# VectorE takes over the normalising step of Flow's layer norms, and two routers' steps move by one chunk

### What does this kernel compute?

```python
def _layernorm(x, axis=-1, eps=1e-05):
    m = jnp.mean(x, axis=axis, keepdims=True)
    v = jnp.var(x, axis=axis, keepdims=True)
    return (x - m) / jnp.sqrt(v + eps)

x = x + _L0_attn_ref(_layernorm(x), ...)   # state space, before Flow
x = x + _L0_ffn_ref(_layernorm(x), ...)    # 64 experts, best 8, gated
x = x + _L1_attn_ref(_layernorm(x), ...)   # softmax attention on features
x = x + _L1_ffn_ref(_layernorm(x), ...)    # 8 experts, best 2, relu squared
x = x + _L2_attn_ref(_layernorm(x), ...)   # linear attention and a convolution
x = x + _L2_ffn_ref(_layernorm(x), ...)    # 4 experts by steps ("steps"), relu
x = x + _L3_attn_ref(_layernorm(x), ...)   # a scan over time
x = x + _L3_ffn_ref(_layernorm(x), ...)    # 8 experts in a zone of the router ("zone"), gated
```

### What was edited?

`normalize` goes from ScalarE to VectorE. ScalarE's form was `rstd * x + shift`, for which GpSimd multiplied mean by rstd and turned the sign; VectorE's form is `(x - mean) * rstd`, so GpSimd's two operations, the tile `shift` and their semaphores go. In every norm GpSimd's rstd stands half a chunk earlier, at offset 3.5 after the norm's base in place of 4, and normalize at 4.4 in place of 5; the transposes stay at 6. The moments of a norm now wait until the norm before it is normalised. In the zone route the affinities, distances and both choice steps stand one chunk earlier, in the step route affinities and choice one chunk later, except for the first group; the transposes of the weights stay at 42 and 45.

```diff
+        if (kind, l, g) == ("att", 2, 0) and 39 <= off <= 42:
+            off -= 1
...
-    return {"pe": ((at + 1, "y_turn"), (at + 6, "x_turn")), "act": ((at + 5, "normalize"), (at + 7, "hi")),
-            "dve": ((at + 2, "add"), (at + 3, "moments"), (at + 8, "lo")), "pool": ((at + 4, "rstd"),), "sp": ()}
+    return {"pe": ((at + 1, "y_turn"), (at + 6, "x_turn")), "act": ((at + 7, "hi"),),
+            "dve": ((at + 2, "add"), (at + 3, "moments"), (at + 4.4, "normalize"), (at + 8, "lo")), "pool": ((at + 3.5, "rstd"),), "sp": ()}
...
     2: joined(post_steps(25.5), {
...
-               (38, "affinities"), (45, "weights")),
-        "act": ((13, "exponentials"), (17, "copies"), (25.5, "y"), (39, "affinities"), (46, "weights")),
-        "dve": ((14, "features"), (15, "sums"), (19, "state"), (23, "divide"), (40, "choose_0"), (41, "choose")),
+               (39, "affinities"), (45, "weights")),
+        "act": ((13, "exponentials"), (17, "copies"), (25.5, "y"), (40, "affinities"), (46, "weights")),
+        "dve": ((14, "features"), (15, "sums"), (19, "state"), (23, "divide"), (41, "choose_0"), (42, "choose")),
...
     3: joined(post_steps(24.5), {
-        "pe": ((12, "project"), (13, "receptance"), (35, "affinities"), (42, "weights")),
-        "act": ((13, "values"), (16, "exponentials"), (17, "receptance"), (36, "affinities"), (38, "distances"),
+        "pe": ((12, "project"), (13, "receptance"), (34, "affinities"), (42, "weights")),
+        "act": ((13, "values"), (16, "exponentials"), (17, "receptance"), (35, "affinities"), (37, "distances"),
                 (43, "weights")),
         "dve": ((13, "peaks"), (14, "arguments"), (14.5, "receptance"), (18, "den"), (19, "num"), (21, "quotient_0"),
-                (22, "quotient_1"), (37, "choose_0"), (39.5, "choose")),
+                (22, "quotient_1"), (36, "choose_0"), (38.5, "choose")),
...
-                def normalize(kind, l, g):
-                    n = plan.norm[kind, l, g]
-                    act.wait_ge(ev["shift"], n + 1)
-                    if n:
-                        act.wait_ge(ev["xn_turned"], n)
-                    for j in range(GT):
-                        last = act.activation(k.xn[:, j, :], x_tile(g, j), ACT.Identity,
-                                              scale=k.rstd[:, j:j + 1], bias=shift[:, j:j + 1])
-                    last.then_inc(ev["xn"], 1)
...
+                def normalize(kind, l, g):
+                    n = plan.norm[kind, l, g]
+                    dve.wait_ge(ev["rstd"], n + 1)
+                    if n:
+                        dve.wait_ge(ev["xn_turned"], n)
+                    for j in range(GT):
+                        last = dve.tensor_scalar(k.xn[:, j, :], x_tile(g, j), k.moments[:, j, 0:1], k.rstd[:, j:j + 1],
+                                                 ALU.subtract, ALU.mult)
+                    last.then_inc(ev["xn"], 1)
...
                     n = plan.norm[kind, l, g]
                     dve.wait_ge(ev["stats"], n + 1)
                     if n:
-                        dve.wait_ge(ev["shift"], n)
+                        dve.wait_ge(ev["xn"], n)
...
                         .then_inc(ev["rstd"], 1)
-                    pool.wait_ge(ev["rstd"], n + 1)
-                    pool.tensor_tensor(shift[:, :], k.moments[:, :, 0], k.rstd[:, :], ALU.mult).then_inc(ev["product"], 1)
-                    pool.wait_ge(ev["product"], n + 1)
-                    pool.tensor_tensor(shift[:, :], shift[:, :], minus[:, 0:1].to_broadcast([P, GT]), ALU.mult)\
-                        .then_inc(ev["shift"], 1)
```

More of the change, by code:

```diff
@@ L807, in flow @@
         top, total, inv = sb("top", [P, GB, 2]), sb("total", [P, GB, 2]), sb("inv", [P, GB, 2])
-        shift, minus = sb("shift", [P, GT]), sb("minus", [P, 1])
         aff, sel, w, rank = (sb(n, [P, GT, E]) for n in ("affinity", "selected", "weights", "rank"))
@@ L852, in flow @@
         ev = events(k, "flow", "padded hi_split lo_split g_done u_done r_done square weighted relu_weighted fused t_done a_done ahi_done alo_done down_done "
-                    "y y_ready y_turned x_done stats moments var rstd product shift xn xn_turned hi lo minus stored "
+                    "y y_ready y_turned x_done stats moments var rstd xn xn_turned hi lo stored "
                     "shell_psum v_psum shell_done vT_done proj_done v_turned r2_done r_len_done q_done v_done proj_used ang_link "
@@ L1422, in step @@
                         y(kind, l, g)
-                    elif name == "normalize":
-                        normalize(kind, l, g)
                     elif name == "hi":
@@ L1791, in step @@
                         moments(kind, l, g)
+                    elif name == "normalize":
+                        normalize(kind, l, g)
                     elif name == "lo":
@@ L1819, in _ @@
                     link.then(pool.memset(part[64:, 2, C - 1, :].bitcast(F32), 0.0))
-                pool.memset(minus[:, :], -1.0).then_inc(ev["minus"], 1)
-                pool.wait_ge(ev["minus"], 1)
                 def rstd(kind, l, g):
```

### What did one profiled run look like?

The page is one execution under the profiler, slowest core; times in us unless marked ns, Lnnn a source line. Parts: engine busy times, 40 slices in busy tenths (PEclk is TensorE's granted clock), DMA queues, the critical chain, the costliest instruction groups (busy, mean ns, idle before and its releaser), DMA issues.

```text
span 1857.8 us, 25249 instructions
## 1 busy us (share of the span) xinstructions
PE 1649.1 (89%) x7956; PEld 1254.2 (68%) x7956; DVE 1214.2 (65%) x2874; ACT 954.0 (51%) x1854; POOL 639.9 (34%) x706
## 2 busy tenths in 40 slices
PE   6989997699999999999999888989889888888899
PEld 6979987477776767676767655666556555555565
DVE  5552446686768686867677857765357677777865
ACT  3612414566565656565655646565535555553532
POOL 2940302355554545454545432321002222211100
PEclk9989977799999999999999989999899999999999
DMA  5002001495423333333334462231000111112232
GB/s 89 1 2 25 1 6 39 126 207 130 100 94 92 92 91 94 89 97 89 98 87 120 125 167 69 71 85 35 18 18 24 29 29 29 46 35 73 86 103 92
DMA packets 131637, 134.83 MB, mean 73 GB/s; under 512 B 57106, under 2 KB 75794, under 8 KB 131506
## 3 DMA queue, kind: packets, MB, share of 16 engines
q1 hardware_dynamic: 121360, 132.29, 27.3%
q10 hardware_dynamic: 10146, 0.94, 0.5%
HBM read 127.87 MB, written 5.31 MB: 72 GB/s over the span
## 4 chain that ended last, share of the span: by engine, by line
PE 41%; DVE 19%; ACT 11%; issue 8%; POOL 3%; DMA 1%; SPq 1%; DVEq 0%; ACTq 0%; POOLq 0%
PE ypsum L1197 4%; PE flow_G L100 4%; PE flow_G L102 4%; PE flow_G L101 4%; DVE flow_a L1766 2%; DVE flow_a L1772 2%; PE flow_U L100 2%; DVE flow_phi L1550 2%; PE flow_U L102 2%; PE flow_U L101 2%; POOL flow_alo L1870 2%; PE ypsum L1178 2%; PE flow_U L1178 2%; ACT flow_ahi L1227 1%; PE flow_side L100 1%
## 5 line engine op out<-in xcount | busy, mean ns | idle before, releaser
L1870 POOL TENSOR_TENSOR flow_alo<-flow_a,flow_ahi 128x512 fp32r<-128x512 f32 x264 | 341.6, 1294 | 338.1 <-ACT flow_ahi L1227 337.6
L100 PE MATMUL flow_G<-xn_hi,flow_hi 128*128 128x512 f32 x520 | 280.7, 540 | 39.2 <-DVE flow_a L1766 20.7
L1766 DVE TENSOR_TENSOR flow_a<-flow_G,flow_mask 128x512 f32<-128x512 f32 x256 | 175.8, 687 | 162.2 <-ACT flow_G L1403 138.4
L1403 ACT ACTIVATE flow_G<-flow_G 128x512 f32<-128x512 f32 x256 | 149.0, 582 | 140.6 <-PE flow_G L102 140.0
L1772 DVE TENSOR_TENSOR flow_a<-flow_U,flow_a 128x512 f32<-128x512 f32 x296 | 204.6, 691 | 9.9
L101 PE MATMUL flow_G<-xn_lo,flow_hi 128*128 128x512 f32 x520 | 210.7, 405 | 0.0
L102 PE MATMUL flow_G<-xn_hi,flow_lo 128*128 128x512 f32 x520 | 210.2, 404 | 0.0
L1227 ACT ACTIVATE flow_ahi<-flow_a 128x512 fp32r<-128x512 f32 x264 | 165.3, 626 | 85.9 <-DVE flow_a L1772 84.4
L100 PEld LDWEIGHTS flow_G<-xn_hi,flow_hi 128*128 128x128 f32 x520 | 101.0, 194 | 105.4 <-issue 44.3
L100 PE MATMUL flow_U<-xn_hi,flow_hi 128*128 128x512 f32 x328 | 132.9, 405 | 17.4 <-DVE flow_a L1772 15.7
L101 PE MATMUL flow_U<-xn_lo,flow_hi 128*128 128x512 f32 x328 | 131.3, 400 | 0.0
(11 more groups left out here) (565 smaller groups left out, 3927.9 us busy)
## 6 DMA issues: line engine op xcount, KB each, us to landing
flow_mask<-mask_rows_top SPq DMA_DIRECT2D x512, 128.0 KB, 3.1
flow_mask<-mask_rows_top SPq DMA_DIRECT2D x64, 256.0 KB, 3.8
flow_mask<-mask_rows_zone SPq DMA_DIRECT2D x64, 256.0 KB, 3.2
flow_step_masks<-mask_rows_steps SPq DMA_DIRECT2D x32, 256.0 KB, 3.2
x<-in_L_attn_x SPq DMA_DIRECT2D x8, 256.0 KB, 5.6
flow_raw<-in_L_ffn_expert_gate_k SPq DMA_DIRECT2D x16, 128.0 KB, 3.6
flow_raw<-in_L_ffn_expert_up_k SPq DMA_DIRECT2D x16, 128.0 KB, 3.7
flow_raw<-in_L_ffn_expert_down_k SPq DMA_DIRECT2D x16, 128.0 KB, 4.1
```

What stands on the lines that cost most here:

```text
L100: pe.matmul(out, w_hi, x_hi, start=start, stop=False)
L1403: act.activation(gate, gate, ACT.Silu).then_inc(ev["r_done"], 1)
L1766: dve.tensor_tensor(out, G[at % 2].psum[:, :], weight, ALU.mult).then_inc(ev["t_done"], 1)
L1870: pool.tensor_tensor(alo[i][:, :], acts[i][:, :], ahi[i][:, :].bitcast(F32), ALU.subtract)\
```

### How long did it take before?

| what | before |
|---|---|
| time, median of 3 runs | 1855.2 us |
| the profiled execution: time, span | 1859.51 us, 1857.8 us |
| busy: TensorE (PE), VectorE (DVE), ScalarE (ACT), GpSimd (POOL) | 89%, 65%, 51%, 34% of the span |
| mean granted clock of TensorE | 0.954 |
| chain that ended last: PE, DVE, ACT, issue, POOL | 41%, 19%, 11%, 8%, 3% |
| one group under the third mixture (starts of the reciprocal L1738 in the chain: 1501.92, 1543.62, 1585.15 us) | 41.7 and 41.5 us, for 16 chunks |

### Did it help?

The kernel now needs 1.1% more time.

The change makes the kernel slower: 1878.78 us, the median of four runs (1872.52 to 1879.76), against 1855.39 us before. The ratio is 1.011, with a 95% interval of 1.0086 to 1.0134. The forecast was 1839 us.

The account below looks back on a forecast made before the run. The prediction took TensorE, busy 89% of the span, to bound Flow; its terms -13 - 6 - 5 + 7 + 1 summed to -16 us, giving 1839 us, 8 times in 10 between 1821 and 1856.

Parts of the forecast that it names:

- TensorE bounds Flow: Whole Flow span: TensorE busy 89%, its matmuls otherwise following without a gap, so the change acts only at TensorE's waits.
- the wait for the normalised tokens: TensorE's waits for tokens from the norms: tokens come about a microsecond earlier, so 6 of 9.7 us go.
- The zone route moved up: Zone route's waits for weights (16.1 us) and affinities (9.7 us): 13 of about 21 us removable expected to go.
- The norms on VectorE: 48 norms: 1.9 us each off ScalarE, 1.1 us each onto VectorE; terms -6, -5 and +7 us.
- The price: VectorE's normalising work: 4 x 0.28 = 1.1 us a norm, by the nearest row, a multiplication by a column.
- the waits behind late gates: TensorE's 20.7 us of waits behind late gates: a quarter, 5 us, expected to go.
- ScalarE's 22.7 us of idle time: In the norms: ScalarE's idle time for two GpSimd operations, which the change removes.
- The step route moved down: Step route's later choice: still three chunks before its transpose, so 1 us lost.
- The terms can be added: Whole kernel: the separate terms -13 - 6 - 5 + 7 + 1 summed to -16 us.
- VectorE's added work reaching TensorE: 54 us more VectorE work over 48 norms, mostly in idle time; an eighth, 7 us, reaches TensorE.
- The way to slower that the prediction named: Norms: VectorE stalls on GpSimd's rstd, 50 us against 24 saved, 1881 us; slower by over 0.3% had chance 0.13.

### Why was the prediction wrong?

The main cause of the slower kernel is the order of two steps on VectorE. The change moved normalize to VectorE at a place (9.4 chunks into a group of the third mixture) that lies just ahead of the old place of the second part of the zone choice (9.5), and in the same edit moved this choice to 8.5, ahead of normalize. VectorE takes its instructions in order, so TensorE's transpose of the normalised tokens waited up to 10.5 us in a group, behind 5.4 us of choosing. With that choice alone put back behind normalize the kernel took 1832.49 us, a ratio of 0.9884 to the kernel before where the change has 1.011. With normalize alone moved ahead of the choice it took 1842.87 us (0.9944), and the wait fell to 4.5 us at most. These two kernels have the two steps in the same order, and the slower one has both a chunk earlier. The 10 us between them lie mostly at the fourth mixture, behind the last reciprocal (121.1 against 114.9 us): there the early choice stands right in front of VectorE's products, and TensorE's up-projection waited up to 9.4 us against 3.1.

The Trainium skill, on the page "PSUM — Partial Sum Buffer", section "Engine vs sequencer instructions", calls the queues of ScalarE, VectorE and GpSimd "strict FIFO". The trace agrees: normalize's operands were ready at 1539.2 us and it began at 1547.7 us, behind work that it didn't need.

The prediction's steps, one by one:

- TensorE bounds Flow, and the change can act only through TensorE's waits. Right in the main: the wait for the normalised tokens grew from 9.7 to 54.2 us. Over the whole span TensorE idled 14.9 us more and was busy 5.3 us more with the same 7956 matmuls.
- The zone route moved up takes 13 us off, by shorter waits for its weights and affinities. Wrong: the zone route's move alone gave a ratio of 1.0019 (1.0002 to 1.0036). The two waits did fall by 18.5 us, but 17.7 us came back as longer waits for the normalised tokens and in the up-projection. TensorE had only come sooner to the next things that VectorE and ScalarE weren't ready to give.
- The norms on VectorE are worth 4 us in sum. About right, by luck: alone they gave 0.998 (0.9961 to 0.9999), some 4 to 5 us. The price was right, 1.12 us a norm expected and 1.11 us seen for four instructions. The terms behind the sum weren't: the wait for the normalised tokens rose from 9.7 to 15.4 us where 6 us were to go, the waits behind late gates stayed at 20.9 us where 5 us were to go, and the largest gain appeared at the zone weights, whose wait fell from 16.1 to 4.6 us. ScalarE's 22.7 us of idle time were also not the price of the two GpSimd operations, which took 0.2 us each: they were only the last of a chain, and without them VectorE still waited 12.9 us for GpSimd's rstd in the changed kernel.
- The step route moved down costs 1 us. Wrong in sign: from the kernel with the norms alone to that with the step route moved too, the ratio falls from 0.998 to 0.9901, 14 us. The prediction looked only at the slack before the weights' transpose. At the old place TensorE waited 13.6 us for the weight rows of the route before; these waits went, and 10.6 us came back at the third mixer's query features. Over the groups of the second mixture the kernel gained 13.6 us in the traces, 4.5 us of them TensorE's idle time and 9.2 us a shorter busy time for the same 691 matmuls, at a granted clock of 0.97 in place of 0.92. Why the clock rose stays open.
- The terms can be added. This is the step that failed. The parts give +0.2% for the zone route alone, -0.2% for the norms alone and -0.8% for the step route on top of the norms, which would be some 15 us faster; together they are 20 us slower. The other 35 us are the interaction of the zone route's move with the two other parts; no kernel separates these two, but the wait that grew is the one behind normalize. The prediction allowed 7 us for VectorE's added work reaching TensorE; the wait for the normalised tokens alone grew by 44.5 us, because the choice got an earlier place and normalize an engine without the two places being laid on one line.
- The way to slower that the prediction named, at 1881 us, had VectorE stalling on GpSimd's reciprocal square root (rstd) in every norm. The time was near by luck, the mechanism was not this one: normalize's place behind the choice made it, while the waits for rstd came to 12.9 us in 12 waits.

The clock is a small part of the loss. After the 10.4 us wait the matmuls of 512 columns started 0.43 us apart in place of 0.24, half rate, which is the lower of TensorE's two clock levels (1.2 of 2.4 GHz), and the granted clock of a group was 0.86 to 0.89 where it was 0.92 to 0.96 before. The Trainium skill describes this on the page "TensorE: Matmul & The Clock Gate", section "HAM oscillation — how this bites in real kernels": a loop whose wait throttles TensorE in every round starts every round at the low clock. The trace agrees with it: after each of the five waits of 10.4 us the four transposes that follow took 1.11 to 1.12 us together, where they took 0.65 to 0.66 us before. But in the kernel before, the 3.2 us waits for the zone weights were followed by the same half rate, so only the difference counts. In the stretch where the loss arises, from the first to the last of the fourth mixer's eight reciprocals (320.6 us before, 352.7 after), TensorE's idle time grew from 46.2 to 74.5 us and its busy time only from 274.5 to 278.2 us: 28 of the 32 us are waiting, 4 are the rate.

### What carries over to other kernels?

Before a step goes to another engine, write down that engine's order around the new place, with the duration of each step in front of it, and for an edit that moves several steps do it with all of them moved. A long step off the critical path, such as a routing choice of 5 us, must not pass in front of a short one that the bottleneck waits for. A wait that disappears is a gain only if the next thing which the bottleneck asks for is ready sooner as well; alone, a shorter wait moves to the next one.

### What did the runs show of the hardware that was not expected?

The first part of the zone choice, moved one chunk up, fell together with GpSimd's work. A `tensor_scalar` on 128x32 that took 0.18 us in a group of the kernel before took 1.11 us after, with the same shape. VectorE's timeline after:

```profile
1531.10 0.18 DVE L1636 TENSOR_SCALAR flow_zone_parts<-flow_affinity 128x32 f32<-128x32 f32 x1
1531.32 1.11 DVE L1637 TENSOR_SCALAR flow_zone_parts<-flow_affinity 128x32 f32<-128x32 f32 x1
1532.46 0.19 DVE L1638 SCALAR_TENSOR_TENSOR flow_zone_parts<-flow_affinity,flow_zone_parts 128x32 f32<-128x32 f32 x1
1532.69 1.15 DVE L1640 SCALAR_TENSOR_TENSOR flow_zone_parts<-flow_zone_parts 128x32 f32<-128x32 f32 x1
```

GpSimd's timeline of the same stretch:

```profile
1531.21 1.18 POOL L1856 TENSOR_TENSOR flow_at_sv<-flow_at_args,flow_at_num 128x512 f32<-128x512 f32 x1 [3.79 <-DVE flow_at_num L1722]
1532.47 1.32 POOL L1857 TENSOR_TENSOR flow_at_sv<-flow_at_sv,flow_at_ov 128x512 f32<-128x512 f32 x1
```

Each long instruction on VectorE starts 0.1 to 0.2 us after one on GpSimd and ends within 0.1 us of its end. The Trainium skill, on the page "SBUF — State Buffer", section "Who interferes with whom", says that one pair of VectorE's ports is shared with GpSimd, and that of two instructions which need it the first holds it for the whole instruction while the other is blocked; the rows agree with it. The two long instructions add some 1.9 us to VectorE's time in this group. It isn't the cause of the loss: the kernel with only the second choice put back has the same 1.11 us in the median for that instruction, and took 1832.49 us.
